# Attention and FFN kernel: the output projection folded into the value projection, four heads per pass

### What is the reference?

```python
xn = _layernorm(x, axis=-1)                              # x: (4, 2048, 4096)
# attention: 32 heads of 128, latents of 12 (queries) and 4 (keys, values)
C_q = xn @ Wq_d + bq_d                                   # 12 wide
C_kv = xn @ Wkv_d + bkv_d                                # 4 wide
q = (C_q @ W_qk + b_qk).reshape(b, s, 32, 4)
scores = einsum('bqhd,bkd->bhqk', q, C_kv) / sqrt(4)
attn = softmax(scores, axis=-1)
V = (C_kv @ Wv_u + bv_u).reshape(b, s, 32, 128)
s = einsum('bhqk,bkhd->bqhd', attn, V).reshape(b, s, 4096) @ Wo + bo
# FFN: base matrix 4096 x 4096, 28 experts of rank 8, two of them per token
logits = xn @ gate_W.T
gate = softmax over the two largest logits, 0 elsewhere
h = einsum('nd,erd->ner', xn, lora_A) * (gate * 2)[:, :, None]
f = xn @ base_W.T + einsum('ner,eor->no', h, lora_B)
out = x + s * silu(f)
```

### What was edited?

The whole program is written anew.

- Wv_u (and bv_u) is multiplied with Wo on the core, 256 output columns at a time (job M, 16 times, 64 matmuls each in four column groups). This gives a 128x4096 matrix Mt, whose rows stand for 32 heads x 4 latents. An output tile then takes one matmul of 512 columns per half of the tokens (job S) in place of 64 matmuls per tile.
- Four heads go together. Scores: four matmuls with 4 rows each at partitions 0, 32, 64 and 96. Sums: four matmuls 32 columns wide that write partitions 0, 32, 64 and 96 of one bank. A step is four heads x 512 queries x 128 keys; there are 256 steps, two per period, and each has two exponentials of 128x1024. Three pairs of banks rotate.
- The own x is read once as bf16 and stays in SBUF. Projections and the first three FFN tiles are taken from the raw x and corrected by mean and column sum; x is centred in place for the rest. The other half of x is worked through during the attention (job O).
- The FFN runs in 58 units of 34 matmuls (one tile x 512 tokens), 17 matmuls per period, in two pieces around the scores.
- silu is taken as z(1+tanh(z/2)), the half folded elsewhere. The first half of the tokens is finished within the attention (job S, periods 70 to 118) and its f32 output is written there; the second half after it.
- Weights are laid out in DRAM so that each partition's part of a load is contiguous.

The core of the diff:

```diff
+def step_of(s):
+    if s < 128:
+        h, r = divmod(s, 64)
+        q, j = divmod(r, 8)
+        return 0, q, 8 * h + j, j == 0, j == 7
+    q, j = divmod(s - 128, 16)
+    return 1, q, j, j == 0, j == 15
+def schedule():
+    A, Z = {}, {}
+    for i in range(3):
+        Z[i] = ("B", i)
+    A[3], A[5], A[8] = ("Q", 1), ("Q", 2), ("Q", 3)
+    for g in range(8):
+        A[6 + 3 * g] = ("O", g)
+    A[29], A[31], Z[31] = ("X", 0), ("X", 1), ("X", 2)
+    for j in range(16):
+        A[34 + 5 * j] = ("M", j)
+    A[112] = ("V", 0)
+    for i in range(4):
+        Z[41 + 8 * i] = ("Q", 4 + i)
+    A[66] = ("P", 0)
+    for i in range(16):
+        p = 70 + (16 * i) // 5
+        assert p not in Z
+        Z[p] = ("S", i)
+    return A, Z
...
+            def ffn(i, a, b):
+                mo, c = 3 + i // 2, i % 2
...
+                    r = xk(ki, c) if ki < 32 else (hg1, hg2)[ki - 32][:, cc(c)]
+                    m = mm(bank(7), wtile(mo)[:, ki * 128:(ki + 1) * 128], r, start=(ki == 0), stop=(ki == 33))
...
+            def slot_wait(k):
+                if k == 0:
+                    t.wait_ge(v_hg, 4)
+                elif k == 1:
+                    t.wait_ge(v_raw, 5)
+                    t.wait_ge(v_ncs, 3)
+                    t.wait_ge(v_kg, 3)
+                elif k == 2:
+                    t.wait_ge(v_hg, 2)
+                else:
+                    kind, n = rel[k - 3]
+                    t.wait_ge(a_exp if kind == "E" else v_job, n)
+            def scores(s):
+                c, q, kt, _, _ = step_of(s)
+                k = slot_of_step[s]
+                slot_wait(k)
+                slot_wait(k + 1)
...
+                for g in range(4):
+                    b = PAIRS[(k + g // 2) % 3][g % 2]
+                    m = mm(bank(b), kT[32 * g:32 * g + 4, kt * 128:(kt + 1) * 128],
+                           qt[32 * g:32 * g + 4, q * HC:(q + 1) * HC])
+                m.then_inc(p_sc, 1)
+            def sums(s):
+                c, q, kt, first, last = step_of(s)
+                t.wait_ge(a_exp, 2 * s + 2)
...
+                for g in range(4):
+                    m = mm(bank(6, p0=32 * g, p1=32 * g + 32), ka[:, kt * 32:(kt + 1) * 32],
+                           pb[:, (s % NPB) * 2048 + g * HC:(s % NPB) * 2048 + (g + 1) * HC],
+                           start=first, stop=last)
+                m.then_inc(p_u, 1)
...
+                elif kind == "M":
+                    t.wait_ge(d_late, 48)
+                    for w in range(8):
+                        if w % 4 == 0:
+                            t.wait_ge(d_wo[w // 4], 16 * (n + 1))
+                        for g in range(4):
+                            h = 4 * w + g
+                            mm(ps[32 * g:32 * g + 32, b0 * HC:b0 * HC + 256], wvb[:, h * 32:(h + 1) * 32],
+                               wob[:, h * 256:(h + 1) * 256], start=(w == 0), stop=(w == 7))
+                        for g in range(4):
+                            h = 4 * w + g
+                            m = mm(ps[32 * g:32 * g + 32, b1 * HC:b1 * HC + 256], bvb[:, h * 32:(h + 1) * 32],
+                                   wob[:, h * 256:(h + 1) * 256], start=(w == 0), stop=(w == 7))
+                    if n > 0:
+                        t.wait_ge(v_job, no[("M", n - 1)])
+                        m = bias_mm(n - 1, b0)
...
+                elif kind == "S":
+                    if n == 0:
+                        t.wait_ge(v_A, 2)
+                    t.wait_ge(v_job, no[("M", n)])
+                    for i in range(2):
+                        m = mm(bank((b0, b1)[i]), Mt[:, (2 * n + i) * 128:(2 * n + i + 1) * 128], Ac[:, 0:HC])
...
+            for p in range(NP):
+                if p in A:
+                    job(("A", p), A[p])
+                i, h = divmod(p, 2)
+                if i < NU:
+                    ffn(i, 17 * h, 17 * h + 8)
+                scores(2 * p)
+                if i < NU:
+                    ffn(i, 17 * h + 8, 17 * h + 17)
+                scores(2 * p + 1)
+                if p > 0:
+                    sums(2 * p - 2)
+                    sums(2 * p - 1)
+                if p in Z:
+                    job(("Z", p), Z[p])
...
+                for i in range(2):
+                    mm(bank(PAIRS[k % 3][i]), Mt[:, (2 * n + i) * 128:(2 * n + i + 1) * 128],
+                       Ac[:, HC:2 * HC]).then_inc(p_so, 1)
...
+            for p in range(NP):
+                for st in (2 * p, 2 * p + 1):
+                    k = slot_of_step[st]
+                    for i in range(2):
+                        b = PAIRS[(k + i) % 3][0] * HC
+                        if i == 0:
+                            s.wait_ge(p_sc, st + 1)
+                            if st >= NPB:
+                                s.wait_ge(p_u, st - NPB + 1)
+                        o = (st % NPB) * 2048 + i * 1024
+                        s.activation(pb[:, o:o + 1024], ps[:, b:b + 1024], AF.Exp).then_inc(a_exp, 1)
...
+                    v.scalar_tensor_tensor(tr6[:, cc(n % 6)], bank(PAIRS[(tail0 + 1 + n // 2) % 3][n % 2]),
+                                           bic[:, n:n + 1], (ur0 if n < 16 else ur1)[:, cc(n % 16)],
+                                           ALU.add, ALU.mult).then_inc(v_tst, 1)
...
+                    v.tensor_tensor(xc[:, cc(m)], xc[:, cc(m)], tr6[:, cc(m % 6)], ALU.add).then_inc(v_tadd, 1)
...
+                if p in Z and Z[p][0] == "S":
+                    for i in range(2):
+                        n = 2 * Z[p][1] + i
+                        sy.wait_ge(v_add, n + 1)
+                        ld(dout.ap()[:, n * T:n * T + HC], xr[:, cc(n % 4)], d_out[n % 4])
+                        if n + 4 < 32:
+                            sy.wait_ge(d_out[n % 4], 16 * (n // 4 + 1))
+                            xres(n + 4)
```

More of the change, by code:

```diff
@@ L12 @@
 BF16 = mybir.dt.bfloat16
+F16 = mybir.dt.float16
 AF = mybir.ActivationFunctionType
@@ new lines @@
+D, T, H, KT, E = 4096, 1024, 32, 32, 28
+HC = 512
+NK = 34
+EPS = 1e-5
+NP = 128
+NU = 58
+NG = 20
+WQ = (0, 8, 17, 25, 34)
+RAW = ((0, 0), (0, 1), (1, 0), (2, 0), (1, 1), (2, 1))
+RBANK = (7, 4, 3, 7, 4, 6)
+PAIRS = ((0, 1), (4, 5), (2, 3))
+NPB = 4
+def step_of(s):
[24 more added lines that the diff above has]
+    return A, Z
@@ new lines, in build @@
+def build():
+    A, Z = schedule()
+    nslot = 0
+    rel = []
+    slot_of_job, slot_of_step = {}, {}
+    njob = 0
+    job_no = {}
+    for p in range(NP):
+        if p in A:
+            njob += 1
+            job_no[("A", p)] = njob
+            slot_of_job[("A", p)] = len(rel)
+            rel.append(("V", njob))
+        for s in (2 * p, 2 * p + 1):
+            slot_of_step[s] = len(rel)
+            rel.append(("E", 2 * s + 1))
+            rel.append(("E", 2 * s + 2))
+        if p in Z:
+            njob += 1
+            job_no[("Z", p)] = njob
+            slot_of_job[("Z", p)] = len(rel)
+            rel.append(("V", njob))
+    tail0 = len(rel)
+    no = {}
+    for key, n in job_no.items():
+        no[(A if key[0] == "A" else Z)[key[1]]] = n
+    u_period = {0: 3, 1: 4, 2: 5, 3: 6}
+    for mo in range(4, 32):
+        u_period[mo] = 4 * (mo - 3) + 4
+    u_at = {p: mo for mo, p in u_period.items()}
+    sq_at = {}
+    for g in range(8):
+        sq_at[4 + 3 * g] = (g, 0)
+        sq_at[5 + 3 * g] = (g, 2)
+    nc = bass.Bass("TRN2", target_bir_lowering=False)
+    din = lambda name, shape: nc.dram_tensor(name, shape, F32, kind="ExternalInput")
+    dx = din("xo", [128, KT * T])
+    dxo = din("xh", [128, KT * T])
+    dpl = din("pwl", [128, KT * 256])
+    dpq = din("pwq", [128, KT * 32])
+    dw = din("w", [32, 128, NK * 128])
+    dbx = din("btx", [128, 768])
+    dwo = din("wo", [16, 128, 32 * 256])
+    dvb = din("wvb", [128, 1024])
+    dbb = din("bvb", [128, 1024])
+    dqk = din("wqk", [64, 1024])
+    dsk = din("selk", [64, 136])
+    dee = din("eedd", [128, 312])
+    de12 = din("e12", [E, 256])
+    dsm = din("smf", [128, 298])
+    dout = nc.dram_tensor("out", [128, KT * T], F32, kind="ExternalOutput")
+    dgs = nc.dram_tensor("uscr", [128, 32 * HC], F16)
@@ L149, in build @@
-        sem = lambda name: es.enter_context(nc.semaphore(name))
[L151 to L159, removed]
@@ L268, in row_bcast @@
-        def row_bcast(t, rows, c0, cw, out0=0, base=CA, src0=0):
-            return t.matmul(arena[out0:out0 + rows, cols(c0, cw, base)], ones_f[0:1, 0:rows],
-                            srow[0:1, cols(c0, cw, src0)], start=True, stop=True, skip_group_check=True)
-        def proj_mm(t, r0, m, c, kt, w, c0, cw):
-            return t.matmul(arena[r0:r0 + m, cols(c0, cw, c)], ktile(w, kt, m), xnT[:, cols(c0, cw, kt * T)],
-                            start=(kt == 0), stop=(kt == KT - 1), skip_group_check=True)
@@ L695, in g_load @@
[L695 to L716 removed]
+        pos = [16512]
@@ new lines, in build, with at, area @@
+        amap = {}
+        def at(name, off, shape, dt):
```

(227 more changed lines are left out.)

1278 lines of the change are left out of this document (638 added, 640 removed).

### What does the profiler show before the change?

One profiled execution on the slowest core, in us unless ns is written; L12 is line 12 of the kernel. 1 busy time (PEld: TensorE's weight loads), 2 busy tenths in 40 slices (PEclk: granted clock), 3 DMA queues, 4 the chain that ended last, 5 costly groups with the idle time before them and its releaser, 6 DMA issues.

```text
span 1896.4 us, 19563 instructions; the slowest of 8 cores (1876.9 to 1896.4 us)
## 1 busy us (share of the span) xinstructions
PE 1722.3 (91%) x7186; PEld 539.5 (28%) x7186; DVE 373.5 (20%) x481; ACT 691.9 (36%) x679; POOL 311.9 (16%) x409
## 2 busy tenths in 40 slices
PE   4578436999999999999999999999985999999997
PEld 1122001222222222222222222222222444444443
DVE  0056140111112112111121121111210111111111
ACT  3300521555555555555555555555550000000000
POOL 3312201110100101101001011010002222222220
PEclk8679555999999999999999999999997999999999
DMA  9959824242332422423324224233208999999996
GB/s 92 147 74 151 123 34 45 28 56 29 42 42 28 56 28 28 56 28 42 42 28 56 29 28 56 29 42 43 28 12 99 159 176 171 170 180 166 175 162 141
DMA packets 318021, 148.06 MB, mean 78 GB/s; under 512 B 290932, under 2 KB 291076, under 8 KB 317700
## 3 DMA queue, kind: packets, MB, share of 16 engines
q0 software_dynamic: 303776, 104.78, 50.6%
q1 hardware_dynamic: 14152, 42.03, 6.1%
HBM read 217.97 MB, written 25.17 MB: 128 GB/s over the span
## 4 chain that ended last, share of the span: by engine, by line
PE 83%; DMA 10%; DVE 3%; ACT 1%; issue 1%; POOL 0%; DVEq 0%; ACTq 0%; POOLq 0%; SPq 0%
PE arena L286 28%; PE arena L472 23%; PE arena L435 14%; PE arena L292 14%; DMA xst<-xT_own 5%; DMA xst<-xT_oth 3%; DMA wo_bf<-wo 1%; ACT xsq L486 1%; DVE xnT L566 1%; PE arena L298 1%; DMA bw_bf<-bwt 1%; PE arena L303 1%; PE arena L308 1%; PE arena L269 1%; PE arena L261 0%
## 5 line engine op out<-in xcount | busy, mean ns | idle before, releaser
L499 ACT ACTIVATE pbuf<-arena 128x1024 bf16<-128x1024 f32 x512 | 522.8, 1021 | 568.4 <-PE arena L435 565.9
L286 PE MATMUL arena<-xnT,bw_bf 128*128 128x512 bf16 x2048 | 519.5, 384 | 17.3 <-DMA bw_bf<-bwt 17.3
L472 PE MATMUL arena<-aoT,wo_bf 128*128 128x512 bf16 x2048 | 444.5, 380 | 20.4 <-DMA wo_bf<-wo 20.3
L435 PE MATMUL arena<-qb,ckv_b 4*128 4x512 bf16 x1024 | 309.1, 381 | 0.0
L292 PE MATMUL arena<-pbuf,kaug 128*8 128x512 bf16 x1024 | 305.4, 380 | 0.4 <-ACT pbuf L499 0.4
L472 PEld LDWEIGHTS arena<-aoT,wo_bf 128*128 128x128 bf16 x2048 | 200.7, 98 | 264.6 <-issue 24.9
L199 POOL DMA_DIRECT2D bw_bf<-bwt x128 | 112.5, 899 | 970.4 <-PE arena L286 929.1
L286 PEld LDWEIGHTS arena<-xnT,bw_bf 128*128 128x128 bf16 x2048 | 167.1, 98 | 342.6 <-issue 200.6
L519 ACT ACTIVATE g_f<-gsl 128x1024 f32<-128x1024 f16 x32 | 33.8, 1057 | 417.2 <-DVE ost L692 417.2
L199 POOL DMA_DIRECT2D wo_bf<-wo x128 | 112.2, 897 | 337.6 <-PE arena L472 326.4
L486 ACT ACTIVATE xsq<-xst 128x1024 bf16<-128x1024 bf16 x64 | 67.4, 1056 | 166.5 <-DMA xst<-xT_oth 114.7
(11 more groups left out here) (113 smaller groups left out, 609.6 us busy)
## 6 DMA issues: line engine op xcount, KB each, us to landing
bw_bf<-bwt POOLq DMA_DIRECT2D x128, 256.0 KB, 6.4
wo_bf<-wo POOLq DMA_DIRECT2D x128, 256.0 KB, 7.9
xst<-xT_own POOLq DMA_DIRECT2D x64, 256.0 KB, 6.1
g_f<-xT_own SPq DMA_DIRECT2D x32, 512.0 KB, 5.4
outT<-ost SPq DMA_DIRECT2D x32, 512.0 KB, 4.9
xst<-xT_oth POOLq DMA_DIRECT2D x32, 256.0 KB, 5.6
gscr<-fsb POOLq DMA_DIRECT2D x32, 256.0 KB, 7.1
gsl<-gscr SPq DMA_DIRECT2D x32, 256.0 KB, 5.2
```

Source lines behind the costliest of these rows:

```text
L286: return t.matmul(arena[0:128, cols(c0, cw, FC)], w, x, start=(ki == 0), stop=(i == 67), skip_group_check=True)
L435: mm = t.matmul(arena[0:128, cols(c0, cw, PB[kt % 2])], ckv_b[0:KL, kt * 128:(kt + 1) * 128], qbs[h % 2][0:KL, cols(c0, cw)], start=True, ...
L472: mm = t.matmul(arena[0:128, cols(c0, cw, PB[mo % 2])], wo_bf[:, cols(ki * 128, 128, (mo % 2) * D)], aoT[:, cols(c0, cw, ki * T)], start=( ...
L499: s.activation(ktile(pbuf, u % NPB, T), arena[0:128, PB[kt % 2]:PB[kt % 2] + T], AF.Exp).then_inc(a_exp, 1)
```

### What were the times without the change?

| Quantity | Before |
|---|---|
| Time, median of three runs | 1894.43 us |
| Time of the profiled execution (span of its slowest core) | 1896.4 us |
| PE (TensorE) busy | 1722.3 us, 91% |
| ACT (ScalarE) busy | 691.9 us, 36% |
| DVE (VectorE) busy | 373.5 us, 20% |
| Chain that ended last | PE 83%, DMA 10%, DVE 3% |
| Granted TensorE clock of the eight cores, mean | 0.935 to 0.942 |
| Software DMA queue | 104.78 MB, 50.6% of 16 engines' span |
| Hardware DMA queue | 42.03 MB, 6.1% |

### What was predicted before the run?

TensorE was to stay the bound, 5.4 us a period against 4.1 us of ScalarE's exponentials. First stage, periods, folding, other jobs and tail made about 1000 us; 20 us of waits gave 1020 us, range 930 to 1180.

### What happened to the run time?

The kernel now needs 50.6% less time.

The kernel after takes 937.37 us, the median of five runs (934.31 to 988.51); the runs of the kernel before beside them have a median of 1902.31 us. The ratio is 0.494, with a 95% interval of 0.4908 to 0.4972. One run, 988.51 us, had four cores at a clock of 0.85 and is left out of the ratio.

What follows compares the result with a forecast made beforehand.

Steps and rivals of the forecast that it cites:

- four matmuls of a set run side by side: Attention scores and sums: four matmuls in different row or column groups overlap, 0.35 us a set, 1.4 us a period; judged likelier.
- The folding jobs: Multiplying Wv_u into Wo on TensorE: 16 jobs of 5 us, 80 us, each 64 narrow matmuls with 64 weight loads.
- The first stage: Work ahead of the attention: 160 us, with 81 us for loading 11.8 MB, then start, raw FFN tiles and gating.
- The loop: 116 attention periods with FFN work: 5.4 us each on TensorE, 4.0 us of it FFN, 626 us before jobs and waits.
- Jobs other than folding, and waits: Extra time beside the periods: 35 us for other jobs, 20 us for waits while wo and w load together.
- The last 12 periods: Attention periods without FFN matmuls, set by ScalarE at 4.2 us each: 50 us.
- the tail: End of the kernel: 45 us, from the evictions of 32 tiles and the last output.
- serial sets at 1350 us: Attention sets not overlapping: 1.06 us a set, 8.2 us a period, about 1350 us in all; no chance given.
- a clock at 1.2 GHz throughout: Loop with serial sets and this clock: 14.1 us a period, 1980 us in all; slower than before, chance 0.01.

### Why was the prediction right?

**The main cause.** The kernel is twice as fast because TensorE, which bound it before and binds most of it after, has half the work in hand: busy 1722 us before, 825 us after. Two parts were measured by putting them back into the changed kernel. With the score and sum matmuls of four heads run one after another instead of side by side it took 1216.3 us, 279 us more than 937.4. With the 1984 matmuls put back that folding Wv_u into Wo saves (an output tile takes one matmul per half of the tokens in place of 32), without loading Wo for them, it took 1326.35 us, 389 us more. The third part is read from the two traces and was not tried alone: what runs ahead of the attention fell from 311 to 127 us, 184 us, with x read once and the other half of the sequence moved into the attention. These three are 852 of the 957 us between 1894.43 and 937.37 us.

No run splits the rest, 105 us. Estimates from the rows: three FFN tiles moved into the gaps of the first stage (204 matmuls of 216 ns, 44 us); the 20 us that PE of the old kernel waited for its first load of Wo; and fewer changes from one form of matmul to another. A change costs about 0.1 us: two matmuls of 216 ns took 0.53 us in the old attention, and the sums take 0.55 us before another form and 0.44 us before the same one. The old loop made three changes in each of 512 steps (one head, one tile of keys), 154 us; the new one makes five in each of 116 periods (17 FFN matmuls, two sets of four score matmuls and two sets of four sum matmuls), 58 us. Less the 37 us of the folding jobs, that is 123 us.

**The condition that the prediction did not name.** Fewer matmuls alone would have brought little where the Wo product stood. The old kernel with only an eighth of those matmuls took 1860 us, 53 us less than the old kernel on the same chip. Behind the matmuls stood a chain of one buffer: the load of the residual x, its addition, silu and the product of the next tile. It accounts for 400 of 407 us of that stage, with a load that took 8.9 us a tile at a DMA share of 1.17. With Wo read in longer runs as well, the load took 6.9 us and the stage 47 us less. The changed kernel has no such chain in its tail: it finishes the first half of the tokens within the attention, and loads the residual of the second half before the tail. Its weight loads also go under the attention, where the DMA share was 0.32 and is now 0.73. What each of the two contributes was not tried apart. The loads fit there only with long runs: with the same weights read in 512-byte runs the changed kernel took 993 us, 56 us more.

**That the four matmuls of a set run side by side** (the scores, or the sums, of four heads) was forecast at 0.35 us a set and held. A set takes 0.22 us, and 0.11 us more where another form of matmul follows; one after another its four take 4 x 0.216 = 0.86 us and the same change. So score sets cost 0.33 us (0.97 us serial) and the two sum sets of a period 0.55 us (1.83 us serial). "TensorEngine Tiling (Array Packing)" in the Trainium skill, section "Theoretical Speedup", gives up to 4x for a dimension of 32 or less; the trace has 3.9x without the change and 2.9x (scores) and 3.3x (sums) with it. The sum sets were sized 0.07 us too long, 17 us over 232 sets.

**The folding jobs** were the term that was furthest off: 16 of 5 us, 80 us, on the thought that 64 narrow matmuls would pay for 64 weight loads. They took 2.3 us each, 37 us: four such matmuls of 256 columns, in four column groups, take 0.11 us with their weight loads (97 ns each) hidden.

**The first stage** was put at 160 us and took 127 us: loading x took 90 us as forecast (81 us and a start), but the raw FFN tiles filled TensorE's gaps, and the gating behind took 37 us and not some 70.

**The loop** of 116 periods was put at 626 us, with 80 for the folding, 35 for other jobs and 20 for waits: 761 us; it took 712 us. FFN and sets were 3.87 + 0.66 + 0.55 = 5.08 us a period, 589 us, where 626 us were forecast. The folding was 43 us shorter. Jobs other than folding, and waits, were too small in the forecast: 55 us against 712 - 589 - 37 = 86 us, of which 40 us are idle time of PE (711.7 - 671.9). So errors of both signs offset each other here, which is luck.

**The last 12 periods**, which have no FFN matmuls, were put at 50 us by ScalarE and took 54 us with their last sums; **the tail**, put at 45 us, took 40. The sum of 1020 us was 83 us high, nearly all of it from three terms sized too large: the folding jobs (43 us), the first stage (33 us), and the FFN and the sets in the loop (37 us), less the 31 us that other jobs and waits were short. The two slow cases, serial sets at 1350 us and a clock at 1.2 GHz throughout, did not come; made serial, the sets brought 1216 us and not 1350. Their period was 7.6 us and not 8.2, some 70 us of the difference, and the rest is in the terms above. The sum of 1980 us for the slowest case was too low by its own terms: 116 periods of 14.1 us are 1636 us, and the other terms 390 us, 2026 us in all; the case stays slower than before either way.

### What carries over to other kernels?

Count matmuls in time slots, not in number: four small ones in different row or column groups took the 0.22 us of one, and a change to another form of matmul added 0.11 us. Before taking an engine's work away in a stage, see what stands behind it there: in the old last stage seven eighths of the matmuls were worth 53 us, as a single-buffered chain took over, and the same work was worth 389 us in a kernel without that chain and with its loads spread over the whole span. Where a second limit lies close behind the first, relieving either alone shows little: long runs alone brought nothing (445 to 444 us), fewer matmuls 53 us, both 100 us.

### What did the runs show of the hardware?

Packing by row groups and by column groups came out alike. Sets of four matmuls with 128 rows and 32 columns of weights took 0.22 us back to back, the time of one. A set with 4 rows in row groups took 0.33 us, but a change of form always stood behind it, which cost the column sets 0.11 us too (0.55 against 0.44 us for two). "TensorE: Matmul & The Clock Gate" in the Trainium skill, section "Measured speedup vs the span model", has 3.07x for four row tiles of 32 rows and 2.38x for three column tiles; with the change counted the sets here come to 2.9x in row groups, near the first, and 3.3x in four column groups.

In the last 12 periods, where only scores and sums are left to TensorE, the granted clock falls to 1.2 GHz (0.54 over the stretch), and a score set's matmuls last 0.62 instead of 0.39 us. Before it fell, PE had begun to wait for ScalarE between its sets:

```profile
841.71 0.40 PE L338 MATMUL ps<-qt,kT 4*128 4x512 bf16 x4 [1.33 <-ACT pbuf L688]
844.49 0.62 PE L338 MATMUL ps<-qt,kT 4*128 4x512 bf16 x4 [1.68 <-ACT pbuf L688]
```

It cost nothing that shows: ScalarE was busy for 48.91 of 50.30 us.

A casting load cost the DMA engines 6.3 us per MB written with the long runs and 10.0 us per MB in the kernel with 512-byte runs (896 us for 89.32 MB), where the old kernel's mix came to 9.2. "DMA: Bandwidth & Descriptors" in the Trainium skill, section "Why small descriptors are slow (HBM only)", puts a fixed cost on each packet and on each descriptor; the direction agrees, and the runs do not tell the two costs apart.

The share in which the DMA engines are busy did not follow the bytes: it was 1.17 at 178 GB/s in the old last stage with an eighth of its matmuls, and 0.78 at 264 GB/s in the last 12 periods of the kernel after.
